# Reordering the expert slots of a fused conditional block, and splitting two more second-layer slots into parts with casts on VectorE and GpSimd

### Which function is being tuned?

```python
# 1: one of three small MLPs per sample, added to x, then layer norm
# 2: layer norm, norm over tokens, style scale and shift, then
probs = softmax(h_flat @ router_w)             # 1024 tokens x 8 experts
gates, idx = top_k(probs, 2); gates = gates / gates.sum(-1)
combine = zeros.at[token, idx].add(gates)
hid  = relu(einsum('nd,edf->nef', h_flat, exp_w1) + exp_b1)   # 128 -> 512
eout = einsum('nef,efd->ned', hid, exp_w2) + exp_b2           # 512 -> 128
y = einsum('ned,ne->nd', eout, combine); x = x + y
# 3: low-rank adapter of the sample's domain, added, layer norm
# 4: rotation of feature pairs by two angles per sample
```

### Which lines change?

Slots are reordered: the first half's sixth expert comes ahead of the second half's first. The four units of slots 2 and 3 (experts 2 and 3, first half, eight chunks) are split too; their `hidh` is a cast of `hid` by VectorE and not a second ReLU by ScalarE. `w2h` and `w2l` of these two experts come from GpSimd, those of expert 0 are new on ScalarE and VectorE, and the other weight casts stand at other units. The slot (0, 4, 5) stays one fp32 matmul per chunk, and the slot (4, 8, 0) is split as the one in its place was not.

```diff
-SLOTS = (... (0, 4, 4), (4, 8, 0), (4, 8, 1), (0, 4, 5), (4, 8, 2), (0, 4, 6), (4, 8, 3), (0, 4, 7), ...)
-SECOND = (1, 5, 2, 3, 6, 7, 4)
+SLOTS = (... (0, 4, 4), (0, 4, 5), (4, 8, 0), (4, 8, 1), (4, 8, 2), (4, 8, 3), (0, 4, 6), (0, 4, 7), ...)
+SECOND = (0, 1, 4, 5, 6, 7)
+POOL_SECOND = (2, 3)
+CAST_UNITS = (4, 5, 6, 7)
 def split_unit(u):
-    return FIRST_SPLIT <= u < LAST_SPLIT
+    return u in CAST_UNITS or FIRST_SPLIT <= u < LAST_SPLIT
 # GpSimd
+            def second_parts(e):
+                n = POOL_SECOND.index(e) + 1
+                pool.wait_ge(ld_rest[1], 16)
+                V.tensor_copy(w2h[e][:], w2raw[:, e, :]).then_inc(pool_hi, 1)
+                pool.wait_ge(pool_hi, n)
+                V.tensor_tensor(w2l[e][:], w2raw[:, e, :], w2h[e][:].bitcast(F32), ALU.subtract).then_inc(pool_lo, 1)
...
             inverse_root(n3, 2, 4)
+            second_parts(2)
+            second_parts(3)
             inverse_root(n1, 4, 8)
             inverse_root(n2, 4, 8)
             add_out(0)
+            add_out(1)
             inverse_root(n3, 4, 8)
 # ScalarE, relu
-                if split_unit(u):
+                if split_unit(u) and u not in CAST_UNITS:
 # ScalarE, behind the units
                 if u == 8:
+                    first_high(5)
+                    second_high(0)
+                if u == 9:
                     styled(2)
                     second_high(1)
...
-                if u == 11:
-                    second_high(2)
+                if u == 13:
                     turned_gates(1)
                     act.wait_ge(ang_set, 1)
                     A_(trig[:], ang[:], ACT.Sin).then_inc(trig_done, 1)
 # VectorE, split_hidden
+                if u in CAST_UNITS:
+                    V.tensor_copy(hidh[u % NBUF][:], hid[u % NHID]).then_inc(cast_ready, 1)
+                    dve.wait_ge(cast_ready, CAST_UNITS.index(u) + 1)
                 V.tensor_tensor(hidl[u % NBUF][:], hid[u % NHID], hidh[u % NBUF][:].bitcast(F32),
 # VectorE, order
             first_low(4)
+            split_hidden(4)
             ... nmr ...
             gate_out(0)
+            split_hidden(5)
             gate_out(1)
+            split_hidden(6)
+            split_hidden(7)
             q2 = turned_stats(2)
+            first_low(5)
             style_factors(2, q2)
             gate_out(2)
+            second_low(0)
             split_styled(2)
+            gate_out(3)
             best_logits(1)
+            second_low(1)
             combine(1)
-            second_low(1)
-            first_low(5)
-            second_low(5)
-            gate_out(3)
...
 # TensorE, output
-                    pe.wait_ge(w2_lo, SECOND.index(e) + 1)
+                    if e in POOL_SECOND:
+                        pe.wait_ge(pool_lo, POOL_SECOND.index(e) + 1)
+                    else:
+                        pe.wait_ge(w2_lo, SECOND.index(e) + 1)
```

More of the change, by code:

```diff
@@ L33 @@
 FRONT = ((0, 2), (2, 4), (4, 8))
-SLOTS = ((0, 4, 0), (0, 4, 1), (0, 4, 2), (0, 4, 3), (0, 4, 4), (4, 8, 0), (4, 8, 1), (0, 4, 5), (4, 8, 2), (0, 4, 6),
-         (4, 8, 3), (0, 4, 7), (4, 8, 4), (4, 8, 5), (4, 6, 6), (4, 6, 7), (6, 8, 6), (6, 8, 7))
-SECOND = (1, 5, 2, 3, 6, 7, 4)
+SLOTS = ((0, 4, 0), (0, 4, 1), (0, 4, 2), (0, 4, 3), (0, 4, 4), (0, 4, 5), (4, 8, 0), (4, 8, 1), (4, 8, 2), (4, 8, 3),
+         (0, 4, 6), (0, 4, 7), (4, 8, 4), (4, 8, 5), (4, 6, 6), (4, 6, 7), (6, 8, 6), (6, 8, 7))
+SECOND = (0, 1, 4, 5, 6, 7)
+POOL_SECOND = (2, 3)
 NS = len(SLOTS)
@@ L104, in split_unit @@
 def split_unit(u):
-    return FIRST_SPLIT <= u < LAST_SPLIT
+    return u in CAST_UNITS or FIRST_SPLIT <= u < LAST_SPLIT
 def splits_until(u):
-    return min(max(u - FIRST_SPLIT + 1, 0), LAST_SPLIT - FIRST_SPLIT)
+    return sum(split_unit(v) for v in range(u + 1))
 def build(nc, x_feat, cols, ints, angles, w_l0, w_small, rows, w1, w2, consts, out):
@@ L344, in build @@
         w2_lo = sem("w2_lo")
+        pool_hi = sem("pool_hi")
+        pool_lo = sem("pool_lo")
+        cast_ready = sem("cast_ready")
         hid_mm = sem("hid_mm")
@@ L501, in _ @@
             add_out(0)
+            add_out(1)
             inverse_root(n3, 4, 8)
-            for s in range(1, 4):
-                add_out(s)
+            add_out(2)
+            add_out(3)
             pick_adapters()
@@ L647, in _ @@
                 if u == 8:
+                    first_high(5)
+                    second_high(0)
+                if u == 9:
                     styled(2)
                     second_high(1)
-                if u == 9:
-                    first_high(5)
                 if u == 10:
+                    second_high(4)
+                if u == 11:
                     gate_exp(1)
                     second_high(5)
-                if u == 11:
-                    second_high(2)
+                if u == 13:
                     turned_gates(1)
@@ L659, in _ @@
                     A_(trig[:], ang[:], ACT.Sin).then_inc(trig_done, 1)
-                if u == 13:
-                    second_high(3)
-                if u == 14:
+                if u == 16:
+                    adapter_rows(0)
+                if u == 17:
                     first_high(6)
                     second_high(6)
-                if u == 16:
+                if u == 18:
                     first_high(7)
                     second_high(7)
[L668 to L671, removed]
                     adapter_rows(1)
@@ L1074, in _ @@
             V.memset(gT[A:A + 1, :], 1.0).then_inc(gT_one, 1)
-            second_low(2)
             gate_out(4)
@@ L1083, in _ @@
                         add_gated(s)
-                if u == 14:
+                if u == 15:
                     rotation_rows()
-                    second_low(3)
-                if u == 15:
+                if u == 17:
                     first_low(6)
+                    second_low(4)
+                if u == 18:
+                    second_low(5)
                     second_low(6)
-                if u == 17:
+                if u == 19:
                     first_low(7)
                     second_low(7)
-                if u == 19:
-                    second_low(4)
             dve.wait_ge(rot_done, 16)
@@ L1264, in output @@
                         pe.wait_ge(ld_first[1], 16)
-                    if s == 2 and c == 0:
+                    if s == 4 and c == 0:
                         pe.wait_ge(ld_rest[1], 16)
@@ L1349, in _ @@
                     start_sum(1)
-                if n == 28:
+                if n == 30:
                     route(1)
-                if n == 31:
+                if n == 34:
                     pe.wait_ge(x2T_init, 2)
```

### What does the profiler show before the change?

One profiled execution on the slowest core, in us unless ns is written; L12 is line 12 of the kernel. 1 busy time (PEld: TensorE's weight loads), 2 busy tenths in 40 slices (PEclk: granted clock), 3 DMA queues, 4 the chain that ended last, 5 costly groups with the idle time before them and its releaser, 6 DMA issues.

```text
span 143.8 us, 2169 instructions
## 1 busy us (share of the span) xinstructions
PE 135.7 (94%) x662; PEld 103.2 (72%) x662; DVE 92.8 (64%) x313; ACT 96.9 (67%) x180; POOL 25.9 (18%) x40
## 2 busy tenths in 40 slices
PE   6969999999999999999999999999999999999950
PEld 6857845999988656465667777887888588997540
DVE  0096898965997117379877997592665624934673
ACT  4352799972829906957799999999989763555010
POOL 4001211210023205012255021120220002220110
PEclk9999999999999999999999999999999999999996
DMA  4999950000006800440865347945345103350011
GB/s 112 220 343 440 431 242 5 0 0 0 5 17 250 170 9 0 75 73 0 177 190 93 65 161 289 308 89 106 79 82 97 36 0 67 79 138 15 0 36 36
DMA packets 7195, 16.30 MB, mean 113 GB/s; under 512 B 968, under 2 KB 2176, under 8 KB 6800
## 3 DMA queue, kind: packets, MB, share of 16 engines
q1 hardware_dynamic: 4816, 12.07, 24.1%
q0 software_dynamic: 1936, 3.43, 14.8%
q10 hardware_dynamic: 432, 0.67, 1.3%
HBM read 12.18 MB, written 0.57 MB: 89 GB/s over the span
## 4 chain that ended last, share of the span: by engine, by line
PE 73%; issue 9%; DVE 7%; DMA 5%; POOL 3%; ACT 1%; SPq 1%; DVEq 0%; POOLq 0%; ACTq 0%
PE bank L1268 12%; PE bank L1242 9%; PE bank L1246 8%; PE bank L1243 8%; PE bank L1259 5%; DMA xf<-x_feat 5%; PE bank L1261 5%; PE bank L1260 5%; PE bank L1131 4%; POOL n_inv L472 2%; PE bank L1139 2%; PE bank L1272 2%; PE bank L1280 2%; PE bank L1287 2%; PE bank L1223 1%
## 5 line engine op out<-in xcount | busy, mean ns | idle before, releaser
L597 ACT ACTIVATE w2m<-bank,wsm 128x512 f32<-128x512 f32 (+1 forms) x60 | 35.1, 609 | 10.4 <-PE bank L1246 9.5
L1242 PE MATMUL bank<-hsh,w1h 128*128 128x512 f32 (+1 forms) x80 | 35.0, 438 | 0.3 <-DVE hsh L856 0.3
L1246 PE MATMUL bank<-hsl,w1h 128*128 128x512 f32 (+1 forms) x80 | 28.0, 350 | 0.0
L1243 PE MATMUL bank<-hsh,w1l 128*128 128x512 f32 (+1 forms) x80 | 27.9, 348 | 0.0
L1268 PE MATMUL bank<-w2m,w2raw 128*128 128x256 f32 (+1 forms) x72 | 24.3, 451 | 0.0
L949 DVE TENSOR_TENSOR hidl<-w2m,hidh 128x1024 fp32r<-128x1024 f32 x12 | 14.7, 1224 | 14.3 <-ACT hidh L601 14.3
L601 ACT ACTIVATE hidh<-bank,wsm 128x512 fp32r<-128x512 f32 x32 | 22.2, 693 | 0.0
L472 POOL TENSOR_TENSOR n_inv<-n_v,expo 128x2 f32<-128x2 f32 (+1 forms) x12 | 10.1, 841 | 58.1 <-DVE n_v L780 58.1
L1242 PEld LDWEIGHTS bank<-hsh,w1h 128*128 128x128 f32 x80 | 15.0, 188 | 6.4 <-issue 3.7
L1243 PEld LDWEIGHTS bank<-hsh,w1l 128*128 128x128 f32 x80 | 15.1, 189 | 4.2 <-issue 2.4
L1246 PEld LDWEIGHTS bank<-hsl,w1h 128*128 128x128 f32 x80 | 15.0, 188 | 2.5 <-DVE hsl L858 0.4
(11 more groups left out here) (162 smaller groups left out, 208.6 us busy)
## 6 DMA issues: line engine op xcount, KB each, us to landing
xb<-gates_all SPq DMA_DIRECT2D x7, 256.0 KB, 3.8
cg<-gates_all SPq DMA_DIRECT2D x7, 256.0 KB, 4.1
branch<-z POOLq DMA_DIRECT2D x7, 256.0 KB, 4.5
w1raw<-w SPq DMA_DIRECT2D x1, 1536.0 KB, 11.0
w2raw<-w SPq DMA_DIRECT2D x1, 1536.0 KB, 14.1
branch<-x POOLq DMA_DIRECT2D x6, 256.0 KB, 4.0
rot<-rot_all SPq DMA_DIRECT2D x1, 1536.0 KB, 7.7
w1raw<-w SPq DMA_DIRECT2D x1, 512.0 KB, 8.5
```

Source lines behind the costliest of these rows:

```text
L597: ins = A_(chunk(hid, n), src, ACT.Relu, bias=b)
L1242: M(o, w1h[w][:, cs], high, start=True, stop=False)
L1243: M(o, w1l[w][:, cs], high, start=False, stop=False)
L1246: M(o, w1h[w][:, cs], low, start=False, stop=True).then_inc(hid_mm, 1)
```

### How fast was the old version?

| what | value |
| --- | --- |
| profiled execution | 145.65 us |
| its span | 143.8 us |
| TensorE matmul busy | 135.7 us (94%) |
| ScalarE busy | 96.9 us (67%) |
| VectorE busy | 92.8 us (64%) |
| GpSimd busy | 25.9 us (18%) |
| granted TensorE clock | 0.992 |
| chain that ended last | TensorE 73%, issue 9%, VectorE 7% |

### What did the forecast say?

The prediction took TensorE, busy 94% of the span, to bound the kernel. Splitting -1.2 us, a TensorE wait +0.7 and the reorder -0.6 summed to -1.1 us, giving 144.2 us, range 143.3 to 145.6.

### Did it help?

The edit hardly moved the run time (+0.35%).

The changed kernel took 145.95 us (median) against 145.28 us for the kernel before; the ratio is 1.0035, 95% interval 1.002 to 1.005. It is 0.35% slower, where 0.7% faster was forecast, with a range of 143.3 to 145.6 us.

A forecast was written before the change was run, and what follows sets the result against it.

The forecast's parts named there:

- GpSimd's passes fit, since it idles: GpSimd's four passes fit if under 2.1 us each, since it idled 8.63 us before its root at 39.89.
- The strongest way to the other side: GpSimd's wide passes at 3.5 us each delay its root 5 us and VectorE's queue: about 148 us; slower overall 0.16.
- Splitting gives 1.2 us of TensorE: Eight second-layer chunks go from 1.55 us unsplit to 1.40 in three parts, removing about 1.2 us of TensorE work.
- VectorE keeps up but for one wait: VectorE's four added casts and subtractions, 8.0 us, between the gatings make TensorE wait some 0.7 us at the third only.
- The reorder gives back 0.6 us: Second half's features used four chunks later: 0.3 us wait goes; VectorE's earlier subtraction loop removes 0.3 us around 72 to 75.

### Why was the prediction wrong?

**The main cause of the outcome.** GpSimd was given four passes over 128x512 weights, two casts and two subtractions that make the rounded and the low parts for two experts. They were put where VectorE makes w2m, the masked weights that TensorE needs for the last sums of the first layer. While such a pass read SBUF, the on-chip memory in which the tiles lie, a VectorE instruction with two SBUF inputs that came to it did not get on: an addition of 128x2 took 1.24 us instead of 0.16, one of 32x18 1.25 instead of 0.17, and the w2m products came late. TensorE waited 1.0 us for the first of them, and its stretch from the last second products of the first layer (line 1159, before line 1139) to the first routing (the router's products for the first half) grew from 12.30 to 13.79 us. With the weight parts made by ScalarE instead (the low parts as plain copies) and the rest of the change kept, the kernel took 144.76 us, ratio 0.9948 to before; with memsets of the same tiles in place of the passes it took 144.76 us as well; with the passes alone added to the kernel before, 146.79 us, ratio 1.0103. The change is a gain of some 0.7 us and a loss of 1.2 to 1.4 us.

**The step that failed: "GpSimd's passes fit, since it idles".** The sum of the prediction put these passes at nothing, and asked only whether they would be over before GpSimd's next own work. They were: 4.45 us from the first start to the last end, and 5.71 us of idle time behind them. What was not asked is what VectorE does in that time; that cost 1.49 us of TensorE's. The strongest way to the other side was put on the same passes, but by another route, that they would be too slow (3.5 us each, measured 0.62 to 1.46) and delay GpSimd's root of a variance; the root was 1.05 us late, because VectorE was late with its input.

The kernel before had shown the conflict from the other side, late in its trace. A GpSimd copy of 33x33, which takes 0.20 us by itself, lasted as long as the VectorE subtraction beside it (a row of VectorE's timeline before and one of GpSimd's):

```profile
74.74 1.23 DVE L949 TENSOR_TENSOR hidl<-w2m,hidh 128x1024 fp32r<-128x1024 f32 x1 [1.06 <-ACT hidh L601]
74.78 1.25 POOL L491 COPY adapt_one<-wsm 33x33 f32 x1 [0.83 <-issue]
```

The Trainium skill states the rule on the page "SBUF — State Buffer", section "Who interferes with whom": a VectorE instruction with two SBUF inputs contends with a GpSimd instruction that reads SBUF, not with one that only writes. It calls the contention an exclusive lock, and says that the order of issue decides who blocks. The traces of the passes agree: the 128x2 addition ended 0.02 us behind the subtraction that ran when it came, and with memsets in place of the passes it took 0.16 us. Read beside the timeline of VectorE before, all of whose instructions from 30.98 to 33.3 us are such, that rule would have priced the passes on the right engine. One pair does not show it: `dev_g`, 128x2 with two SBUF inputs, ran at 30.54 us in its 0.16 us within the record of GpSimd's root (30.13 to 30.83), which reads two elements a partition. How much a GpSimd instruction must read to hold VectorE up, no run here tells.

**Splitting gives 1.2 us of TensorE: right.** A chunk in three parts takes 1.39 us from start to start, unsplit 1.55, and TensorE's busy time fell from 135.7 to 134.5 us. With the four units unsplit again, and the passes still there, the kernel took 146.77 us (ratio to before 1.0109), 0.8 us more than the changed one.

**VectorE keeps up but for one wait: right, and a little over-priced.** A unit's cast and subtraction took 1.9 us, and TensorE lost some 0.5 us at the third of the four units, not 0.7. Timeline of TensorE after:

```profile
51.80 0.39 PE L1282 MATMUL bank<-hidh,w2h 128*128 128x512 f32 x1
...
52.97 0.47 PE L1282 MATMUL bank<-hidh,w2h 128*128 128x512 f32 x1 [0.33 <-issue]
```

The third unit's subtraction ended at 52.87 us, and the run of five second-layer chunks around it took 4.74 us from 49.00, where 0.70 us each and a first layer of 0.70 make 4.2.

**"The reorder gives back 0.6 us": wrong, it gave back less than 0.1.** The forecast had two pieces: the wait for the second half's features goes (0.3 us), and VectorE reaches its loop of subtractions for the later split units about 1 us sooner, so that small waits go there (0.3 us). The first wait did go, and it was larger than the 0.32 us shown as idle. Timeline of TensorE before:

```profile
58.93 0.47 PE L1242 MATMUL bank<-hsh,w1h 128*128 128x512 f32 x1 [0.32 <-DVE hsh L856]
...
59.90 1.02 PE L1268 MATMUL bank<-hid_more,w2raw 128*128 128x512 f32 x2
```

From the second-layer chunk at 57.59 to this one at 59.90 is 2.31 us, 0.76 over the usual 1.55. But the small waits behind it grew. The second routing moved two chunks back on TensorE, and VectorE, which idles 2.31 us until it comes, has its work up to the loop behind it. From that routing to the last unsplit chunk TensorE took 71.82 - 63.58 = 8.24 us, before 72.12 - 60.75 = 11.37, which is 3.13 less; from the routing to its loop VectorE took 72.62 - 63.58 = 9.04 us, before 72.42 - 60.75 = 11.67, only 2.63 less. So VectorE did reach the loop 0.86 us sooner, counted from the first routing (37.02 us behind it, before 37.88), and TensorE was there sooner still. Timeline of TensorE after:

```profile
71.82 1.02 PE L1291 MATMUL bank<-w2m,w2raw 128*128 128x512 f32 x2
...
73.94 0.47 PE L1282 MATMUL bank<-hidh,w2h 128*128 128x512 f32 x1 [0.40 <-issue]
...
84.97 0.40 PE L1282 MATMUL bank<-hidh,w2h 128*128 128x512 f32 x1
...
86.74 0.48 PE L1282 MATMUL bank<-hidh,w2h 128*128 128x512 f32 x1 [0.21 <-issue]
```

73.94 - 71.82 = 2.12 us, 0.57 over the distance of 1.55, where the kernel before lost 0.10; 86.74 - 84.97 = 1.77 us, 0.38 over 1.39, where it lost 0.15, since the rows of the rotation (2.8 us of VectorE) now stand right ahead of that unit's subtraction. With the four units unsplit the same two distances are 2.11 and 1.77 us, so these waits belong to the reorder and not to the splitting. In that kernel the stretch from the first routing to the second adapter products took 54.01 us against 54.09 before: gain and loss of the reorder cancel. The pieces say the same: 0.76 - 0.47 - 0.23 = 0.06 us.

So without the passes the change brings 0.7 us and not the 1.1 us forecast. The pieces named here, the splitting, the wait at the third unit, the features' wait and the two grown waits, add up to -1.24 + 0.54 - 0.76 + 0.47 + 0.23 = -0.76 us, and the traces show 53.40 - 54.09 = -0.69 us for that stretch.

### What carries over to other kernels?

Time in which GpSimd is idle is not free time: before work that reads SBUF goes there, look at what VectorE does in the same microseconds, and whether TensorE waits for it. A VectorE record much longer than the same shape takes elsewhere, that ends with a GpSimd pass, holds a wait that no list of waits shows; the chain of work that ended last shows it as VectorE time. An order on one engine that removes a wait can start another engine's chain later, so follow the moved work (here the second routing) to its next user as well, and compare what each of the two engines gains up to the point where they meet.

### What did the runs show of the hardware?

An instruction of VectorE as small as two elements a partition, 0.16 us by itself, took 1.24 us beside a GpSimd subtraction of 1.26 us. GpSimd is held up as well: of two equal casts of 128x512, the one that began while VectorE's two-input instructions ran took 1.00 us and the other 0.62, and of two equal subtractions one took 1.46 us and the other 1.26. The first w2m product, which began 0.01 us ahead of the slower cast, took 0.54 us, about its usual length (0.55 before). Memsets of the same tiles took 0.52 us each, and the VectorE instructions beside them kept their lengths. ScalarE's casts held nothing up either where they met such instructions: two of 0.62 us ran beside VectorE subtractions of 0.67 and 0.43 us, which took 0.67 and 0.42 before.

The idle time that the profile shows on TensorE behind an fp32 matmul was smaller than what was lost: 0.32 us were shown where the distance from one second-layer chunk to the next was 0.76 us too long. The idle time counts from the end of the pair's record of 1.02 us, while the next matmul starts 0.46 us behind the pair's start when nothing holds it up (56.50 behind 56.04).
